# The layer change of a two-layer transformer kernel in another order, with later weight loads and early activation tables

**Trace summary.** The page is one execution under the profiler, slowest core; times in us unless marked ns, Lnnn a source line. Parts: engine busy times, 40 slices in busy tenths (PEclk is TensorE's granted clock), DMA queues, the critical chain, the costliest instruction groups (busy, mean ns, idle before and its releaser), DMA issues.

```text
span 427.8 us, 6216 instructions
## 1 busy us (share of the span) xinstructions
PE 386.8 (90%) x2084; PEld 175.1 (41%) x2084; DVE 295.0 (69%) x841; ACT 215.8 (50%) x428; POOL 91.1 (21%) x146
## 2 busy tenths in 40 slices
PE   8599878989999897999999978888979999988896
PEld 5334532323324233585846625513233333222555
DVE  6772799869887934464496346798977888952643
ACT  1134127757776784605164220156766777685430
POOL 4999999910001000000000000001000110000000
PEclk9889999989999999999999989969998999999999
DMA  6055534477100000000000441000234000000001
GB/s 184 14 140 133 191 113 123 145 212 197 53 2 2 3 0 2 0 2 1 2 0 2 122 151 60 2 0 1 76 88 144 28 3 0 3 0 2 0 2 55
DMA packets 19837, 24.14 MB, mean 56 GB/s; under 512 B 5438, under 2 KB 16083, under 8 KB 19483
## 3 DMA queue, kind: packets, MB, share of 16 engines
q1 hardware_dynamic: 14538, 21.37, 16.4%
q0 software_dynamic: 3808, 1.73, 1.9%
q10 hardware_dynamic: 1460, 0.66, 0.5%
HBM read 19.38 MB, written 4.14 MB: 55 GB/s over the span
## 4 chain that ended last, share of the span: by engine, by line
PE 69%; DVE 17%; DMA 4%; ACT 4%; issue 3%; SPq 2%; DVEq 0%; ACTq 0%
PE bank L1173 12%; DVE nmax L983 10%; PE bank L1315 9%; PE bank L1339 9%; PE bank L1299 9%; PE bank L1351 8%; PE bank L1325 3%; ACT prob L1123 3%; PE bank L1369 2%; PE bank L1302 2%; DMA Qs<-mT 2%; PE bank L1232 2%; PE bank L1275 2%; PE bank L1266 1%; PE bank L1203 1%
## 5 line engine op out<-in xcount | busy, mean ns | idle before, releaser
L983 DVE TENSOR_REDUCE nmax<-bank 128x1 f32<-128x512 f32 x256 | 164.9, 681 | 40.1 <-PE bank L1339 39.5
L1123 ACT ACTIVATE prob<-bank 128x512 f32<-128x512 f32 x256 | 134.8, 603 | 43.9 <-PE bank L1351 43.2
L1339 PE MATMUL bank<-Ks,Qs 81*128 81x512 bf16 x256 | 96.6, 389 | 13.9 <-DVE nmax L983 8.0
L1351 PE MATMUL bank<-Qs,Ks 83*128 83x512 bf16 x256 | 96.0, 388 | 8.3 <-ACT prob L1123 4.2
L608 POOL DMA_DIRECT2D Qs<-mT x24 | 13.6, 566 | 277.5 <-ACT mT L1130 232.4
L1173 PE MATMUL bank<-prob,Va 128*32 128x512 f32 x512 | 70.8, 626 | 0.2
L1339 PEld LDWEIGHTS bank<-Ks,Qs 81*128 81x128 bf16 x256 | 24.8, 98 | 81.0 <-DVE nmax L983 45.9
L1112 ACT ACTIVATE big<-bank 128x512 f32<-128x512 f32 (+1 forms) x46 | 27.0, 597 | 45.6 <-PE bank L1302 45.6
L1315 PE MATMUL bank<-w,big 128*128 128x144 f32 (+1 forms) x320 | 44.5, 303 | 0.4 <-DVE nmax L983 0.4
L1351 PEld LDWEIGHTS bank<-Qs,Ks 83*128 83x128 bf16 x256 | 24.7, 98 | 38.8 <-ACT prob L1123 15.4
L1315 PEld LDWEIGHTS bank<-w,big 128*128 128x128 f32 (+1 forms) x320 | 37.9, 189 | 6.0 <-DVE nmax L983 1.0
(11 more groups left out here) (168 smaller groups left out, 428.1 us busy)
## 6 DMA issues: line engine op xcount, KB each, us to landing
Ks<-qk_parts SPq DMA_DIRECT2D x36, 108.0 KB
Qs<-qk_parts SPq DMA_DIRECT2D x36, 108.0 KB
qk_parts<-prob SPq DMA_DIRECT2D x4, 384.0 KB, 3.2
mod<-modulation SPq DMA_DIRECT2D x5, 288.0 KB, 5.7
Ks<-qk_parts SPq DMA_DIRECT2D x6, 216.0 KB
Qs<-qk_parts SPq DMA_DIRECT2D x6, 216.0 KB
w<-in_L_cond_w_dram SPq DMA_DIRECT2D x3, 432.0 KB, 4.6
w<-in_L_cond_w_dram SPq DMA_DIRECT2D x4, 288.0 KB, 4.0
```

What stands on the lines that cost most here:

```text
L983: V.tensor_reduce(nmax[:, half, odd * NT + k:odd * NT + k + 1], bank[:, :], AX.X, ALU.max, negate=True).then_inc(s_free, 1)
L1123: A.activation(probs[:, k % 2, j, :], bank[:, :], ACT.Exp, scale=SCALE).then_inc(t_free, 1)
L1339: M.matmul(bank[:, :], Qs[b][0:MROW, h_, k4 * P:(k4 + 1) * P], Ks[b][0:MROW, h_, :], start=True, stop=True).then_inc(s_full, 1)
L1351: M.matmul(bank[:, :], Ks[b][0:SROWS, h0 + k4, k * P:(k + 1) * P], Qs[b][0:SROWS, h0 + k4, :], start=True, stop=True).then_inc(t_full, 1)
```

**Old kernel.**

| | us |
|---|---|
| median of 3 runs | 432.92 (430.05 to 435.04) |
| the profiled execution | 429.91 |
| its span, first to last instruction | 427.8 |
| PE busy | 386.8 (90%) |
| DVE busy | 295.0 (69%) |
| ACT busy | 215.8 (50%) |
| POOL busy | 91.1 (21%) |
| mean granted clock of PE | 0.971 |

**Computes.**

```python
def _L0(x, c, ...):
    mod = silu(c) @ w_adaln + b_adaln
    sh_msa, sc_msa, g_msa, sh_mlp, sc_mlp, g_mlp = split(mod, 6)
    h = ln(x) * (1 + sc_msa) + sh_msa
    q, k, v = heads(h @ w_qkv + b_qkv)
    o = softmax(q @ k.T * hd ** -0.5) @ v
    x = x + g_msa * (o @ w_proj + b_proj)
    xf = ln(x) * (1 + sc_mlp) + sh_mlp
    cw = weights of the top 2 of (xf @ w_gate), softmax over the two
    hmid = gelu(einsum('tc,ech->eth', xf, w1) + b1)
    eo = einsum('eth,ehc->etc', hmid, w2) + b2
    return x + g_mlp * einsum('te,etc->tc', cw, eo)

def _L1(x, c, ...):
    # the same attention with its own weights, then
    h = gelu((ln(x) * (1 + scale_f) + shift_f) @ w_fc1 + b_fc1) @ w_fc2 + b_fc2
    return x + gate_f * h
```

**Patch.** Five edits. In layer 1 the second turn stands after slot (0,2) instead of (0,3), and the four q/k/v stages behind it each move a slot forward; the pieces of image 1 are issued after slots (1,3), (2,0), (2,2), (3,0). The bias sums become a stage of their own, `ybias`; for image 1 it stands right after the turn for layer 1. For that turn the ninth chunk of `fc1` is held back until after the turn, and q/k/v comes before all four tiles of `fc2` instead of between the second and the third. The 21 transfers of `late` begin at slot 8, that is (2,0), of layer 0. ScalarE gets one-element activations, `bring_table`, that bring a table: gelu after the second gate and after the last slot of each layer, the exponential after the last ("max") stage of layer 1.

```diff
         else:
-            after[0, 3] = [("turn", l, 1, "a")]
-            after[1, 0] = [("qkv", l, 1, 0, 1)]
-            after[1, 1] = [("qkv", l, 1, 1, 2)]
-            after[1, 2] = [("qkv", l, 1, 2, 3)]
-            after[1, 3] = [("qkv", l, 1, 3, QKV)]
+            after[0, 2] = [("turn", l, 1, "a")]
+            after[0, 3] = [("qkv", l, 1, 0, 1)]
+            after[1, 0] = [("qkv", l, 1, 1, 2)]
+            after[1, 1] = [("qkv", l, 1, 2, 3)]
+            after[1, 2] = [("qkv", l, 1, 3, QKV)]
...
-            s += [("fc1", 0, 0, 0, CHH), ("turn", 0, 1, "a"), ("fc2", 0, 0, 0, 2), ("proj", 0, 1), ("ln", 0, 3),
+            s += [("fc1", 0, 0, 0, CHH), ("turn", 0, 1, "a"), ("ybias", 0), ("fc2", 0, 0, 0, 2), ("proj", 0, 1), ("ln", 0, 3),
...
-            s += [("ln", 1, 0), ("fc1", 1, 0, 0, CHH), ("turn", 1, 0, "a"), ("fc2", 1, 0, 0, 2),
-                  ("qkv", 1, 0, 0, QKV), ("fc2", 1, 0, 2, NT), ("fc1", 1, 1, 0, 5), ("max", B, 0),
+            s += [("ln", 1, 0), ("fc1", 1, 0, 0, CHH - 1), ("turn", 1, 0, "a"), ("ybias", 1), ("fc1", 1, 0, CHH - 1, CHH),
+                  ("qkv", 1, 0, 0, QKV), ("fc2", 1, 0, 0, NT), ("fc1", 1, 1, 0, 5), ("max", B, 0),
                   ("fc1", 1, 1, 5, 7), ("max", B, 1), ("fc1", 1, 1, 7, CHH)]
...
+LATE_FROM = 8
...
-PIECES_AT = (((0, 1), (0, 3), (1, 1), (1, 3)), ((2, 0), (2, 1), (2, 3), (3, 1)))
+PIECES_AT = (((0, 1), (0, 3), (1, 1), (1, 3)), ((1, 3), (2, 0), (2, 2), (3, 0)))
...
-                if stage[0] == "slot" and late:
+                if stage[0] == "slot" and late and (stage[1] or NT * stage[2] + stage[3] >= LATE_FROM):
...
+                elif kind == "ybias":
+                    b = stage[1]
+                    finish()
+                    dve.wait_ge(cw_ready, b + 1)
+                    dve.wait_ge(ld_w[0], 16 * LATE0)
+                    for e in range(E):
+                        for k in range(NT):
+                            if e == 0:
+                                ins = V.tensor_scalar(y[:, k, :], b2bc[:, 0, :], cw[b][:, k, 0:1], None, ALU.mult)
+                            else:
+                                ins = V.scalar_tensor_tensor(y[:, k, :], b2bc[:, e, :], cw[b][:, k, e:e + 1],
+                                                             y[:, k, :], ALU.mult, ALU.add)
+                        link(ins)
...
+            def bring_table(f):
+
+                A.activation(exr[0:1, 0:1], ex[0:1, 0:1], f)
...
                     A.activation(gex[:, :, :], lg[:, :, :], ACT.Exp).then_inc(gate_exp, 1)
+                    if b:
+                        bring_table(ACT.Gelu_apprx_tanh)
...
+                if kind == "tail" and stage[2] == 0:
+                    bring_table(ACT.Gelu_apprx_tanh)
+                if stage == ("max", B, UNIT_LEAD - 1):
+                    bring_table(ACT.Exp)
```

**Estimate beforehand.** TensorE was taken to carry the chain nearly everywhere, so its waits counted. Terms 4.0 + 4.1 + 0.4 + 1.1 = 9.6 us gave 420.3 from 429.9; half the 3.0 us median offset made it 422, range 417 to 428.5.

**Effect.** New time over old: 0.9877, so faster.

The changed kernel took 425.39 us in the median of 4 runs (424.65 to 425.89) beside 432.06 us of the kernel before: ratio 0.9877, 95% interval 0.9832 to 0.9923. So it is faster by 5 to 7 us. 422 was forecast, 3.4 us too low, and the range 417 to 428.5 holds the measured time. The profiled execution took 425.89 us with a span of 423.9, only 4.0 us under the profiled one of before.

What follows compares the result with a forecast made beforehand.

Steps and rivals of the forecast that it cites:

- I take the whole: Layer 0's slots (1,0) and (2,0): with the loads gone, all 4.6 us of waits and half clock were to go.
- 1.0 late: Slot (4,0) of layer 0: a maximum of image 1 meeting the delayed loads, priced 0 to 1.0 us, 0.6 taken.
- 0, if the pieces alone hold it up: Layer 0's slots: low bound of the loads' gain, if image 1's pieces and not the loads delay the maxima.
- cover of 0.3 us: Layer change: VectorE starts fc2's additions at about 233.2, TensorE wants the first bank back at 233.9; a 0.3 us margin.
- I let it move and not vanish: Layer 1: the 1.7 us clock fall behind slot (2,2) was expected behind the moved turn instead; turn's term 0.4 us.
- Rival A: Layer 1's turn: its wait costs more than it saves, clock falling there and at (2,2); 425 us, chance 0.16.
- Rival E: ScalarE's tables: the skill's rule of a 1.38 us drain would win 1.4 us more at the tail; 420.6, chance 0.03.
- The offset: Whole kernel: the runs' median lay 3.0 us above the profiled execution; half was carried over, from 420.3 to 422.
- B: Layer 0: loads only move the stall, GpSimd's transfer lands some 3 us late and the clock falls; 426, chance 0.13.
- C: Pieces alone hold the maxima, 4.6 us don't come, and the clock falls at the layer change; 428.5, chance 0.07.
- D: Layer 1: after the turn's wait the clock stays at 1.2 GHz, making the kernel slower; 437 us, chance 0.03.
- half clock lasts beyond two slots: Layer 1, behind the turn: one of three listed signs that the prediction is wrong.

Runs made afterwards that it cites:

- e5: The kernel before with one line changed, the weight loads starting at slot 8 instead of slot 0: 430.68 beside 431.75 us, ratio 0.9999.
- e7: The kernel before with the layer change's new order and the bias sums as a stage alone: 428.50 beside 431.75 us, ratio 0.9953.
- f3: The kernel before with only layer 1's second turn one slot sooner and its pieces moved along: 430.52 beside 431.67 us, ratio 0.9952.
- e8: The kernel before with only the four activations that bring ScalarE's tables in idle time: 429.59 beside 431.75 us, ratio 0.9973.
- f1: The changed kernel itself, measured and profiled a second time: 424.66 beside 431.67 us for the kernel before, ratio 0.983.
- e3: The changed kernel with the weight loads from slot 8 held to one in a slot: 424.36 us, ratio 0.9876 to the kernel before.
- f4: The changed kernel with loads from slot 0, each issued behind its slot's maxima transfer on SyncE's queue: 425.29 us, ratio 0.9839 to the kernel before.

**Why the prediction was right, and where it was wrong.**

The sum said 9.6 us, the chip says 5 to 7. By the means of the columns it is about 0 for the loads, 4.4 for the order, 2.1 for the turn and 1.0 for the tables, 7.5 in all; by the times of the parts alone (e5, e7, f3, e8) it is 0, 2.0, 2.1 and 1.2, together 5.3. That the time fell in the range was in part luck: the loads were put 4 us too high and the turn 1.7 too low.

**Weight loads: wrong in size, 4.0 forecast, about 0 measured.** The failed step is "I take the whole" of the 4.6 us. The cause was right (the waits go with the loads, and GpSimd's transfer makes TensorE wait 1.07 us at slot (4,0), where "1.0 late" was the upper bound). But the 2.89 us of both waits with the half clock behind them were a long draw: in the other four profiles read with loads from slot 0 the two waits come to 0.6 to 1.5 us, without a fall. And the price of the new wait was taken at 0.6 between 0 and 1.0; it was 1.07 to 1.32 in four of five profiles. What goes and what comes are of one size. The low end, "0, if the pieces alone hold it up", was the right number for another reason.
The Trainium skill (DMA: Bandwidth & Descriptors, section Queues, rings and completion order) says that a DMA engine serves the queues that have work in turn, a packet at a time. From this the prediction's rule was drawn that a small transfer doesn't wait for another queue's backlog. The traces don't agree with that rule: 5.1 us under the loads, 1.8 us with the loads paced, in the same place.

**q/k/v ahead of the second products: right in its own stretch.** 4.1 forecast, 4.2 between the two profiles, 4.4 in the means. How much of it reaches the whole execution is open: alone (e7) the order gained 2.0 us, 0.3 to 3.8. The cover of 0.3 us that was called thin held: the second products run without a gap (10.62 us for 80) as VectorE's additions begin at 232.71, before the 233.9 at which the prediction had TensorE want the bank.

**The turn: right in sign, 0.4 forecast, 2.1 measured.** The fall of the clock behind slot (2,2) goes in every profile with the new place, and "I let it move and not vanish" was half right: half clock in slots (0,0) to (0,3) lasts longer in f1, e3 and f4, and a new fall stands behind the turn in after; in f3 it vanished. The step that failed is the price of the move, 1.4 us of waiting and 1.7 of a moved fall: measured it is 1.9 in the mean (3.4 in the first group less the 1.5 of q/k/v), against 4.0 won in the third group where 1.9 of waiting and 1.7 of clock were counted. What half clock costs in those first slots is not one figure: e5 has 3.4 us more of it than before and takes 1.8 us longer, but after with 10.2 us of it and f4 with 17.1 both take 23.82. The wait at the turn is long only where TensorE ran at 2.4 GHz ahead of it (2.71 us in after, 2.38 in f3); where it came at 1.2 GHz it arrives later and waits 0.66 us (f1, e3, f4). The forecast of 2.3 us for that wait was one of two cases. Rival A (it costs) is what the two profiles show if one reads no third: 118.93 against 117.50 us. Five against five it is 118.0 against 120.1.

**Tables: right.** 1.0 at the tail forecast, 0.92 measured; 0.1 for `fc1` of layer 0 forecast, 0.12 measured (102.44 with, 102.56 without, both with the order). Rival E is refuted: by it the tail would have won 1.4 more than the 1.0 forecast.

**The offset: wrong.** Half of the 3.0 us between profile and median was to go with the waits. The profiled execution of before was in fact a draw made of a short start (61.17, mean 62.4), long slots of layer 0 (108.46, mean 105.7) and short slots of layer 1 (117.50, mean 120.1). With the means of its columns (62.4, 105.7, 107.0 and 120.1, and the tail as it is) it would have taken 1.4 us more, 431.3: about the median.

The rivals B (the stall moves) and C (no gain from the loads) hold in part. The wait moves to slot (4,0), but with 1.1 us of the 3 that B gave it and no fall behind it. C said that the 4.6 us would not come; they didn't, though the loads were the cause, and its fall at the layer change didn't come either. D didn't occur: half clock behind the turn lasted 6.9 us in after and ended. (The longest fall of before was 6.8 us, from 280.4 to 287.2, not the 6.4 that D read from a window.) The longest, from 277 to 294 in f1, had begun ahead of the turn. It lay over three slots, which the prediction had named as a sign of being wrong ("half clock lasts beyond two slots"), and the kernel was faster all the same.

**What to carry to other kernels.**

A wait of TensorE for a transfer, and the half clock behind it, vary from one execution to the next; a term read from one such wait is one draw, and here the mean (1.4 us) was half of what the first profile showed (2.89). The steady terms here are those made of work alone: an order that puts the long chain ahead of independent work, and a table load in a gap, gave in their own stretches what was counted, to 0.3 us. Cut several profiles of related kernels at the same points of the timeline, and a column that is steady or scattered tells at once which terms can be trusted.

**What the runs showed of the hardware that was not expected.**

The same wait at the same place is followed by half clock in one execution and not in the next. In after TensorE waits 1.51 us for the maxima's split ahead of slot (0,0), and the granted clock is 0.57 from 60 to 64 (the first row of the stretches above). In f1 the wait is as long, another of 1.20 us follows, and the clock stays at 1.00. The two timelines, after first, then the stretch of f1:

```profile
59.27 0.22 PE L1372 MATMUL bank<-identb,mpart 128*16 128x128 bf16 x1 [1.51 <-DVE mpart L761]
```

```profile
59.00 0.22 PE L1372 MATMUL bank<-identb,mpart 128*16 128x128 bf16 x1 [1.51 <-DVE mpart L761]
...
65.41 0.22 PE L1372 MATMUL bank<-identb,mpart 128*16 128x128 bf16 x1 [1.20 <-DVE mpart L761]
```

```profile
62.00:105.00 43.00, 41.58 (x238) 13.09 (x236) 40.09 (x76) 32.59 (x66) 24.40 (x28) 1.00 0.43 127
```

At the turn it is the same: the fall follows 2.71 us of waiting in after and doesn't follow 2.38 us in f3. So the prediction's reading, which went by the length of the wait, was too simple. The length alone doesn't decide it, and what does stays open here.

SyncE's queue can stand. Behind ten loads issued from 91.11 on, one more issue took 4.30 us in after, where the others take 0.35 to 0.6 each. In before the same issue takes 0.40 us, and in e3 with the loads paced 0.34; in all five profiles with the loads back to back from slot 8 it takes 3.23 to 4.44. After first, then before:

```profile
97.29 3.58 SPq L506 DMA_DIRECT2D w<-in_L_cond_w_dram  x7
100.92 4.30 SPq L506 DMA_DIRECT2D b2bc<-in_L_cond_b_dram  x1
105.26 0.43 SPq L506 DMA_DIRECT2D wqkv<-in_L_cond_w_qkv_dram  x1
```

```profile
99.34 0.40 SPq L505 DMA_DIRECT2D b2bc<-in_L_cond_b_dram  x1
```

No wait of TensorE came of it in these profiles.
